# Adding the squares of a norm on GpSimd before TensorE averages them

## What was changed

In 38 of the 40 products of squares GpSimd first adds the second tile's squares onto the first's, in place, and TensorE makes one matmul of the sum in place of two. The two norms of the first row's input keep the old form. Nothing is changed in the means. Five signals are new; TensorE waits for the fold where it waited for the square. All four engines' task lists are written anew (some 600 lines of lists, cut here to the start of GpSimd's `turn`).

```diff
+            def fold(squares):
+
+                return pool.tensor_tensor(squares[:, 0], squares[:, 0], squares[:, 1], ALU.add)
+
+            def l0_fold(b, c):
+                pool.wait_ge(li_sq.sem, li_sq.at(b, c + 1))
+                fold(sq0(b, c)).then_inc(li_fold.sem, 1)
+
+            def lb_fold(b, c, w):
+                pool.wait_ge(lb_sq.sem, lb_sq.at(b, c + 1))
+                fold(w.sqb).then_inc(lb_fold_done.sem, 1)
...
             def turn(row, last):
 
-                l0_product(row, 1, wave); l0_out(row, 1, wave); expert_product(row, 0); expert_product(row, 1)
-                expert_low(row, 0); expert_low(row, 1); expert_product(row, 2); expert_low(row, 2)
-                expert_product(row, 3); head_product(row); expert_product(row, 4); expert_low(row, 3)
...
+                l0_product(row, 1, wave); lf_fold(row, 0); expert_fold(row, 0); l0_out(row, 1, wave)
+                head_fold(row, 1); expert_product(row, 0); expert_product(row, 1); expert_low(row, 0)
+                expert_low(row, 1); expert_product(row, 2); head_product(row); expert_product(row, 3)
...
+            def folded(out, rhs):
+
+                return pe.matmul(out, meanw[:], rhs[:, 0], start=True, stop=True)
+
...
             def l0_var(b, c):
-                pe.wait_ge(li_sq.sem, li_sq.at(b, c + 1))
-                average(lin_bank(b, c), sq0(b, c)).then_inc(li_var.sem, 1)
+                if b == 0:
+                    pe.wait_ge(li_sq.sem, li_sq.at(b, c + 1))
+                    average(lin_bank(b, c), sq0(b, c)).then_inc(li_var.sem, 1)
+                else:
+                    pe.wait_ge(li_fold.sem, li_fold.at(b - 1, c + 1))
+                    folded(lin_bank(b, c), sq0(b, c)).then_inc(li_var.sem, 1)
...
             def lb_variance(b, c, w):
-                pe.wait_ge(lb_sq.sem, lb_sq.at(b, c + 1))
-                average(lb_bank(w), w.sqb).then_inc(lb_var.sem, 1)
+                pe.wait_ge(lb_fold_done.sem, lb_fold_done.at(b, c + 1))
+                folded(lb_bank(w), w.sqb).then_inc(lb_var.sem, 1)
```

More of the change, by code:

```diff
@@ L554, in build @@
         lin_up = sig("lin_up", NC * E)
+        li_fold = sig("li_fold", NC)
+        lb_fold_done = sig("lb_fold_done", NC)
+        lf_fold_done = sig("lf_fold_done", NC)
+        le_fold = sig("le_fold", NC)
+        m_fold = sig("m_fold", NC)
         sg_done = sig("sg_done", NC * E)
@@ L751, in state_add, with head_fold, lf_fold, expert_fold @@
                 pool.tensor_tensor(out, chunk(gx, c), sy[:, n % 2], ALU.add).then_inc(y_acc.sem, 1)
+            def fold(squares):
[6 more added lines that the diff above has]
+                fold(w.sqb).then_inc(lb_fold_done.sem, 1)
+            def head_fold(b, c):
+                pool.wait_ge(le_sq.sem, le_sq.at(b, c + 1))
+                fold(sq1).then_inc(le_fold.sem, 1)
+            def lf_fold(b, c):
+                pool.wait_ge(lf_sq.sem, lf_sq.at(b, c + 1))
+                fold(sq2_of(b)).then_inc(lf_fold_done.sem, 1)
+            def expert_fold(b, c):
+                pool.wait_ge(m_sq.sem, m_sq.at(b, c + 1))
+                fold(sqm_of(b)).then_inc(m_fold.sem, 1)
             def head_product(b):
@@ L805, in opening @@
[L805 to L809, removed]
@@ new lines, in turn @@
+            def turn(row, last):
+                l0_product(row, 1, wave); lf_fold(row, 0); expert_fold(row, 0); l0_out(row, 1, wave)
+                head_fold(row, 1); expert_product(row, 0); expert_product(row, 1); expert_low(row, 0)
+                expert_low(row, 1); expert_product(row, 2); head_product(row); expert_product(row, 3)
+                expert_low(row, 2); expert_product(row, 4); expert_low(row, 3); expert_low(row, 4)
+                expert_product(row, 5); expert_product(row, 6); expert_low(row, 5); expert_product(row, 7)
+                expert_low(row, 6); expert_low(row, 7); ffn_task(row + 1, 0, 0); ffn_task(row + 1, 0, 1)
+                ffn_task(row + 1, 0, 2); state_sum(row, 1, 0); ffn_task(row + 1, 0, 3); state_sum(row, 1, 1)
+                gated_out(row, 0); ffn_task(row + 1, 0, 4); ffn_task(row + 1, 0, 5); state_sum(row, 1, 2)
+                ffn_task(row + 1, 0, 6); expert_out(row, 0); state_sum(row, 1, 3); state_sum(row, 1, 4)
+                ffn_task(row + 1, 0, 7); state_sum(row, 1, 5); state_sum(row, 1, 6); state_sum(row, 1, 7)
+                state_sum(row, 1, 8); state_sum(row, 1, 9); state_sum(row, 1, 10); state_sum(row, 1, 11)
+                ffn_task(row + 1, 0, 16); state_sum(row, 1, 12); ffn_task(row + 1, 0, 17)
+                ffn_task(row + 1, 0, 18); state_sum(row, 1, 13); state_sum(row, 1, 14); ffn_task(row + 1, 0, 19)
+                state_sum(row, 1, 15); ffn_task(row + 1, 0, 20); ffn_task(row + 1, 0, 21); lf_fold(row, 1)
+                l0_low(row + 1, 1); ffn_task(row + 1, 0, 22); expert_fold(row, 1); ffn_task(row + 1, 0, 23)
+                lb_fold(row + 1, 0, wave); expert_product(row, 8); expert_low(row, 8); expert_product(row, 9)
+                lb_fold(row + 1, 1, wave); l0_product(row + 1, 0, wave); l0_out(row + 1, 0, wave)
+                expert_product(row, 10); expert_low(row, 9); head_fold(row + 1, 0); expert_product(row, 11)
+                expert_low(row, 10); expert_product(row, 12); expert_low(row, 11); expert_product(row, 13)
+                expert_low(row, 12); expert_product(row, 14); expert_low(row, 13); expert_product(row, 15)
+                expert_low(row, 14); expert_low(row, 15); ffn_task(row + 1, 1, 0); ffn_task(row + 1, 1, 1)
+                state_sum(row + 1, 0, 0); ffn_task(row + 1, 1, 2); gated_out(row, 1); ffn_task(row + 1, 1, 3)
+                expert_out(row, 1); ffn_task(row + 1, 1, 4); state_sum(row + 1, 0, 1); ffn_task(row + 1, 1, 5)
+                state_sum(row + 1, 0, 2); ffn_task(row + 1, 1, 6); ffn_task(row + 1, 1, 7)
+                state_sum(row + 1, 0, 3); state_sum(row + 1, 0, 4)
+                if not last:
+                    l0_fold(row + 2, 0)
+                state_sum(row + 1, 0, 5); state_sum(row + 1, 0, 6); state_sum(row + 1, 0, 7)
+                state_sum(row + 1, 0, 8)
+                if not last:
+                    l0_fold(row + 2, 1)
+                state_sum(row + 1, 0, 9); state_sum(row + 1, 0, 10); ffn_task(row + 1, 1, 16)
+                state_sum(row + 1, 0, 11); ffn_task(row + 1, 1, 17); state_sum(row + 1, 0, 12)
@@ L1239, in turn @@
+                hidden1(row, 0, 0); hidden1(row, 0, 1); hidden1(row, 0, 2); q_expo(row + 1, wave)
+                hidden1(row, 0, 3); hidden1(row, 0, 4); turn_copy(row + 1, wave); hidden1(row, 0, 5)
                 hidden1(row, 0, 6); hidden1(row, 0, 7); gate_exp(row, 0); head_square(row, 1); head_root(row, 1)
@@ new lines, in turn @@
+                expert_gate(row, 0); ffn_high(row + 1, 0, 3); decay(row, 18); decay(row, 19)
+                ffn_task(row + 1, 0, 5); ffn_task(row + 1, 0, 6); ffn_high(row + 1, 0, 4); ffn_high(row + 1, 0, 5)
+                ffn_task(row + 1, 0, 7); ffn_high(row + 1, 0, 6); decay(row, 20); decay(row, 21); decay(row, 22)
+                c_copy(row, 20); ffn_high(row + 1, 0, 7); decay(row, 23); decay(row, 24); decay(row, 25)
+                c_copy(row, 22); ffn_task(row + 1, 0, 8); ffn_task(row + 1, 0, 9); ffn_high(row + 1, 0, 8)
@@ new lines, in turn @@
+                decay(row, 26); decay(row, 27); ffn_high(row + 1, 0, 9); ffn_task(row + 1, 0, 10); c_copy(row, 24)
+                ffn_high(row + 1, 0, 10); ffn_task(row + 1, 0, 11); ffn_high(row + 1, 0, 11)
+                ffn_task(row + 1, 0, 12); decay(row, 28); ffn_high(row + 1, 0, 12); ffn_task(row + 1, 0, 13)
+                ffn_high(row + 1, 0, 13); ffn_task(row + 1, 0, 14); ffn_high(row + 1, 0, 14)
+                ffn_task(row + 1, 0, 15); ffn_high(row + 1, 0, 15); decay(row, 29); split_input(row + 1, 1)
@@ L1262, in turn @@
+                ffn_task(row + 1, 0, 22); ffn_high(row + 1, 0, 22); lf_root(row, 1); expert_square(row, 1)
                 ffn_task(row + 1, 0, 23); ffn_high(row + 1, 0, 23); lf_affine(row, 1); l0_gate(row + 1, 0)
@@ new lines, in turn @@
+                lb_affine(row + 1, 0, wave); expert_high(row, 9); lb_root(row + 1, 1, wave); expert_silu(row, 11)
+                expert_high(row, 10); head_square(row + 1, 0); expert_silu(row, 12); head_root(row + 1, 0)
+                expert_silu(row, 13); expert_high(row, 11); head_affine(row + 1, 0); expert_high(row, 12)
+                expert_silu(row, 14); expert_high(row, 13); head_b16(row + 1, 0); expert_silu(row, 15)
+                softplus(row + 1, 0); expert_high(row, 14); expert_high(row, 15); lb_affine(row + 1, 1, wave)
@@ new lines, in turn @@
+                ffn_task(row + 1, 1, 0); ffn_task(row + 1, 1, 1); decay(row + 1, 0); ffn_high(row + 1, 1, 0)
+                decay(row + 1, 1); ffn_high(row + 1, 1, 1); ffn_task(row + 1, 1, 2); ffn_task(row + 1, 1, 3)
+                expert_gate(row, 1); ffn_high(row + 1, 1, 2); ffn_task(row + 1, 1, 4); carry_state(row + 1, 0)
```

(154 more changed lines are left out.)

574 lines of the change are left out of this document (215 added, 359 removed).

## What the kernel has to compute

```python
def _layernorm(x, axis=-1, eps=1e-05):
    m = jnp.mean(x, axis=axis, keepdims=True)
    v = jnp.var(x, axis=axis, keepdims=True)
    return (x - m) / jnp.sqrt(v + eps)
...
    x = L0_attn_x
    xn = _layernorm(x, axis=-1)
    s = _L0_attn_ref(xn, ...)      # ends in a layer norm of its own
    g = _silu(_L0_ffn_ref(xn, ...))
    x = x + s * g
    xn = _layernorm(x, axis=-1)
    s = _L1_attn_ref(xn, ...)      # a layer norm at its head and one before its feed-forward
    g = _silu(_L1_ffn_ref(xn, ...))
    x = x + s * g
...
# in _L1_ffn_ref
        rms = jnp.mean(xf * xf, axis=-1, keepdims=True)
```

## The kernel as it stood

| | before |
|---|---|
| median of 3 runs | 1682.33 us (1680.08 to 1685.45) |
| profiled execution, its own time | 1689.71 us |
| profiled execution, span | 1688.0 us |
| TensorE busy | 1446.5 us (86%) |
| VectorE busy | 1270.5 us (75%) |
| ScalarE busy | 1148.5 us (68%) |
| GpSimd busy | 934.1 us (55%) |
| mean granted TensorE clock | 0.954 of full |

### Profiler output for the unedited kernel

One profiled execution on the slowest core, in us unless ns is written; L12 is line 12 of the kernel. 1 busy time (PEld: TensorE's weight loads), 2 busy tenths in 40 slices (PEclk: granted clock), 3 DMA queues, 4 the chain that ended last, 5 costly groups with the idle time before them and its releaser, 6 DMA issues.

```text
span 1688.0 us, 16227 instructions
## 1 busy us (share of the span) xinstructions
PE 1446.5 (86%) x5425; PEld 632.1 (37%) x5425; DVE 1270.5 (75%) x1565; ACT 1148.5 (68%) x1525; POOL 934.1 (55%) x483
## 2 busy tenths in 40 slices
PE   4988798877999898987999989887799978867987
PEld 1443343333444344432444334343244433422333
DVE  2855997759867996767967799665996689569962
ACT  3528875568758886558765798555775878658854
POOL 2243482378608656077743685317870666629865
PEclk8999998999999999989999999899999999989999
DMA  8010002001200101001020010200102000110000
GB/s 189 22 38 1 26 0 88 25 1 38 99 15 0 63 1 76 37 0 36 28 88 1 0 63 1 88 25 1 38 31 83 0 9 5 57 56 0 1 0 25
DMA packets 12580, 57.12 MB, mean 34 GB/s; under 512 B 1978, under 2 KB 2002, under 8 KB 8530
## 3 DMA queue, kind: packets, MB, share of 16 engines
q1 hardware_dynamic: 11682, 49.79, 8.0%
q0 software_dynamic: 816, 6.30, 1.7%
HBM read 53.98 MB, written 7.36 MB: 36 GB/s over the span
## 4 chain that ended last, share of the span: by engine, by line
PE 50%; DVE 17%; POOL 11%; ACT 11%; issue 10%; DMA 1%; POOLq 0%; DVEq 0%; SPq 0%; ACTq 0%
PE psf L1454 8%; DVE st L2175 6%; PE psu L1624 6%; PE psy L1609 5%; PE psf L1351 3%; DVE psu L2158 3%; ACT L877 3%; PE psy L1702 3%; PE psu L1351 3%; PE psu L1727 3%; POOL gate L775 2%; PE psf L1432 2%; POOL gx L751 2%; POOL g2p L729 2%; PE psy L1476 2%
## 5 line engine op out<-in xcount | busy, mean ns | idle before, releaser
L877 ACT ACT_TABLE_LOAD x266 | 341.3, 1283 | 60.5 <-PE psu L1727 20.4
L751 POOL TENSOR_TENSOR gx<-gx,sy 128x1024 f32<-128x1024 f32 x120 | 289.5, 2412 | 63.0 <-DVE sy L2192 58.3
L775 POOL TENSOR_TENSOR gate<-gate,lin 128x1024 f32<-128x1024 f32 x56 | 134.7, 2410 | 238.4 <-DVE lin L2298 206.8
L1454 PE MATMUL psf<-g1p,h2w 128*128 128x512 f16 x768 | 178.0, 381 | 1.2 <-ACT tf L944 1.2
L1076 ACT ACTIVATE da<-delta,aneg 128x512 f32<-128x512 f32 x256 | 167.8, 712 | 0.9
L2158 DVE TENSOR_TENSOR psu<-so,psu 128x1024 f32<-128x1024 f32 x128 | 156.6, 1224 | 3.4 <-PE psu L1571 1.4
L729 POOL TENSOR_TENSOR g2p<-tf,g2p 128x512 fp32r<-128x512 f32 x64 | 87.5, 1372 | 129.1 <-ACT g2p L967 129.0
L2175 DVE TENSOR_TENSOR_SCAN st<-da,carry,psu 128x512 f32<-128x512 f32 x128 | 156.7, 1266 | 1.5
L2175 DVE TENSOR_TENSOR_SCAN st<-da,psu 128x512 f32<-128x512 f32 x128 | 149.1, 1206 | 9.0 <-ACT carry L1091 5.9
L782 POOL TENSOR_TENSOR alo<-gate,ahi 128x1024 f16<-128x1024 f32 x60 | 131.0, 2195 | 25.1 <-ACT ahi L1176 24.8
L724 POOL TENSOR_TENSOR hp<-tf,hp 128x512 f16<-128x512 f32 x64 | 74.4, 1170 | 112.0 <-ACT hp L956 112.0
(11 more groups left out here) (356 smaller groups left out, 3085.6 us busy)
## 6 DMA issues: line engine op xcount, KB each, us to landing
mw<-in_mlp_w SPq DMA_DIRECT2D x6, 2048.0 KB, 8.0
wf<-in_wf SPq DMA_DIRECT2D x7, 1024.0 KB, 6.0
mw<-in_mlp_w SPq DMA_DIRECT2D x6, 1024.0 KB, 10.0
xn<-in_x SPq DMA_DIRECT2D x8, 512.0 KB, 5.3
xr<-in_x SPq DMA_DIRECT2D x8, 512.0 KB, 3.5
out<-outc SPq DMA_DIRECT2D x8, 512.0 KB, 3.5
spill<-kept SPq DMA_DIRECT2D x3, 1030.0 KB, 4.0
back<-spill SPq DMA_DIRECT2D x3, 1030.0 KB, 5.1
```

The costliest lines, as they stand in the source:

```text
L751: pool.tensor_tensor(out, chunk(gx, c), sy[:, n % 2], ALU.add).then_inc(y_acc.sem, 1)
L775: pool.tensor_tensor(gate_at(x), gate_at(x), lin_at(b, x)[:], ALU.mult).then_inc(af_done.sem, 1)
L877: act.preload_act_table_set(name)
L1454: last = pe.matmul(banks[m], w[:, t, cols], src[:, half, t], start=(t == 0 and half == 0), stop=(t == KF - 1 and half == 1))
```

## Timing with the edit

Run time went down by 0.92%.

| | before | after |
|---|---|---|
| median of 20 runs | 1687.58 us (1678.74 to 1697.00) | 1671.49 us (1664.35 to 1678.84) |
| ratio, 95% interval | 1 | 0.9908 (0.9891 to 0.9925) |
| profiled execution, span | 1688.0 us | 1668.5 us |

The change made the kernel 0.92% faster, 15.5 us of 1687.58. The forecast was made from the first three runs of the kernel before: 1671 of 1682.33 us, 11 us or 0.67%. That 1671 also stands in the table is in part luck, since the median before moved up by 5 us with more runs.

What follows compares the result with a forecast made beforehand. TensorE was taken as nearest to full, 1446.5 of 1688.0 us busy and 50% of the last chain. 1682 - 24 (products) + 12 (waits) + 2 (GpSimd queue) = 1672, rounded down to 1671 us, range 1654 to 1688.

Steps and rivals of the forecast that it cites:

- The work saved: TensorE: 38 of the 40 products of squares lose half, 0.86 us each at the full clock, 33 us in all.
- Its share on the path: Norms whose product hides under another engine's chain give nothing back; about 24 us of TensorE's 33 lie on the path.
- TensorE's 50% of the chain: Profile before: TensorE made up 50% of the chain that ended last, with 11% on GpSimd.
- The fold's cost: 38 GpSimd additions of 128x512, 1.3 us each with a hand-off: 12 us of waits and 2 us of queueing.
- 12 us of longer waits: TensorE's about 18 waits for squares grow 1.3 us each, 23 us in all; half taken as hidden by new orders.
- 2 us of queueing: GpSimd's queue, 55% busy: a fold stands behind a 2.4 us addition or delays one that VectorE or TensorE awaits.
- That the new orders hide folds: Task lists: the new orders put other work into TensorE's waits, hiding half of the 23 us.
- the strongest way to the other side: Serial norm chains: folds late by 2.4 us at 15 norms cost 36 us, not 14; about 1694 us; slower 0.17.

## Afterwards

### Why the prediction was right, and where its sum was not

The main cause of the 15.5 us: TensorE, busy for 86% of the span, makes 38 products of squares of 128x512 in float32 in place of 76. Measured with the second tile's squares left out and nothing added, that gives 18 us in the new task lists (from 0.9958 of the time of the kernel before to 0.9849) and 14 us in the old ones (0.9917). The 38 additions on GpSimd take 10 us back (0.9849 to 0.9908). The new lists by themselves, with the old products, bring 7 us (0.9958, 0.9931 to 0.9984). -18 + 10 - 7 = -15. The parts don't stand alone, and taken in another order they are other numbers: in the old lists the halved products bring 14 us, the folds then cost 31 us, and the new lists then bring 32 us. So the saved TensorE work is where the time comes from, and the new lists are what lets the folds be paid out of it.

- **The work saved.** The prediction reckoned 38 halves of 0.86 us, 33 us of TensorE. Right: with them gone TensorE's busy time fell from 1446.5 to 1412.8 us in the old lists and from 1442.3 to 1414.7 us in the new ones, 33.7 and 27.6 us.
- **Its share on the path**, taken as 24 us. Too high with nothing else changed: 18 us in the new lists, 14 us in the old. TensorE's 50% of the chain would have given 17 us; one case doesn't show that this share is a guide. Beside the folds the same work was worth more: making the product twice in the changed kernel cost 36 us. The prediction's 24 us lies between and was tied to neither case.
- **The fold's cost**, 12 us of longer waits and 2 us of queueing. Near enough in the lists of the change: 10 us measured (6 to 14) once the products are halved. The fold takes 1.27 us. With its hand-offs the square's average ends 0.45 us later at the full clock (2.50 for 2.05 us), and hardly later where the clock was low in both kernels, as the product shrinks from 3.43 to 2.01 us there. At a third norm it cost 1.4 us, since the granted clock was 1.00 in its product before and 0.50 after the longer wait. The prediction reckoned 23 us of longer waits with nothing put between and halved them for the new orders. TensorE's waits for squares grew by 42.8 us in the old lists and by 21.7 us in the new. So the new orders did halve them, but from a higher number, and about half of the 21.7 us reached the end.
- **That the new orders hide folds.** Right, and they must. The same folds in the old lists cost 31 us, more than the 14 us that the products gave, and the kernel was 17 us slower than before (1.0100). TensorE's waits for squares and folds were 74.5 us there, 44.4 us in the change. One fold stood 1.85 us behind a running addition, and TensorE's idle time before that product was 5.44 us. Folds that come late were named as the strongest way to the other side, with 36 us for them. About 10 us of it arose in the last row, where the folds' places may not be the best.
- **The lists themselves**, priced at nothing. This term was missing. They hold 236 table loads on ScalarE for 266 of before, 30 x 1.283 = 38.5 us of its time. With the 30 put back into the new lists without folds the kernel took 1.0036 of before, 13 us more than without and 6 us more than before. In the changed kernel they cost 23 us. So fewer table loads are enough to explain the lists' own 7 us. What the other moves bring or cost isn't shown: no run joins one engine's new list with the old ones of the others.

The sum forecast a gain of 11 us and 15.5 were measured. It came near because misses offset each other, which is luck: the product was overrated by 6 us and the fold by 4, and 7 us of the lists were left out. The direction rested on the right mechanism: TensorE's saved work is worth more than the folds cost, as long as the new orders hide part of them.

The Trainium skill, page "ScalarE: Activation LUTs", section "What ACT_TABLE_LOAD costs", gives about 1283 ns for the load, and 2.66 us for a whole switch with a drain. The trace agrees on the load (1283 ns mean of 236) and not on the drain. In the kernel before, where every one of the 266 loads is a switch, ScalarE goes on at once (start, us):

```profile
567.97 0.62 ACT L956 ACTIVATE hp<-tf 128x512 f16<-128x512 f32 x1
568.61 1.28 ACT L877 ACT_TABLE_LOAD   x1
569.90 1.33 ACT L1076 ACTIVATE da<-delta,aneg 128x512 f32<-128x512 f32 x2
```

The load began 0.02 us after the instruction ahead of it had ended, and the next began 0.01 us after the load. Where ScalarE waited for nothing behind a load, it went on within 0.02 us in 226 of 227 cases. At the end of the kernel a reload cost 22.8 / 30 = 0.76 us or less, by the dearer of the two kernels with 30 of them put back.

### What to carry to other kernels

Moving work from the fullest engine to one with room costs a hand-off in a serial chain. Here it paid only where the lists were rewoven, so that the receiving engine was free when the operand was ready and the waiting engine had something to do; the same move in the old order lost 17 us. When a diff "works orders out anew", count in each list what depends on order alone, such as table switches, before pricing its stated purpose. Price a piece of work in the kernel in which it will stand: in the same lists the half product was worth 18 us without the folds and 36 us beside them, so one such number alone misleads.

### What the runs showed of the hardware that was not expected

- The costs don't add. The second product was worth 18 us with no folds in the kernel and 36 us beside them; 30 table loads were worth 13 us with the old products and 23 us in the changed kernel. Taking the new lists for the old ones gave 7 us with whole products, 11 us with half ones (0.9917 to 0.9849) and 32 us with the folds (1.0100 to 0.9908).
- A reload of a table that is already there takes the same 1283 ns and is not skipped: 30 of them had 38.5 us.
- A GpSimd addition of 128x512 in float32 in place took 1.26 to 1.27 us by the medians of the tiles (one of `sq` 1.56 us).
- A float32 product of 512 columns took 0.86 us at the full clock and 1.72 us at the lower level. The length of the pause just before it does not tell which: after 2.33 us of idle TensorE the same product of the kernel before ran at a granted clock of 1.00 in one row (671.54, 1.98 us for four records) and of 0.50 in the next (1077.09, 3.78 us).
